# Relative-key attention: tables made in the projection, tile-contiguous terms, guard rows on GpSimd

### What does this kernel compute?

```python
q, k, v = proj(Wq, bq), proj(Wk, bk), proj(Wv, bv)      # (2, 16, 2048, 16)
idx = clip(pos[None, :] - pos[:, None], -20, 20) + 20
rk2, rv2 = rel_k[idx], rel_v[idx]
attn1 = einsum('bhqd,bhkd->bhqk', q, k)
attn2 = einsum('bhqd,qkd->bhqk', q, rk2)
attn  = softmax((attn1 + attn2) / sqrt(16), axis=-1)
w1 = einsum('bhqk,bhkd->bhqd', attn, v)
w2 = einsum('bhqk,qkd->bhqd', attn, rv2)
out = (w1 + w2).transpose(0, 2, 1, 3).reshape(B, S, E) @ Wo.T + bo
```

### Which lines change?

- The tables are built by the same operations in `project_qkv`, ahead of VectorE's loop there, from loads that follow the first load of the input; they stay in memory for `attention`. The relative-value table is built in place.
- The four heads are copied behind the last one by `attention`'s SyncE, between its first loads and its loop.
- `band` is laid out as (head, key tile, column) in place of (column, head, key tile): ScalarE writes it through a rearranged view of the accumulator, and VectorE's additions read consecutive columns.
- In the loop GpSimd makes both guard rows, with the rows' sign turned and the operands' ones turned to minus ones; the first pair is still made by ScalarE and VectorE.

```diff
@@ -60,10 +60,11 @@
-def project_qkv(nc, t, scratch):
+def project_qkv(nc, t, scratch, tables):
...
+    ktab, vtab, rvb = tables
@@ -85,7 +86,11 @@
...
-        v_out, pad_out = sem("v_out"), sem("pad_out")
+        v_out = sem("v_out")
+        rk, rkb, msk = sb("rk", [KS, TAB], F32), sb("rkb", [KS, 2], F32), sb("msk", [KS, 3], F32)
+        kf, kr = sb("kf", [KS, TAB], F32), sb("kr", [KS, TAB], F32)
+        kp = [sb(f"kp{i}", [KS, TAB], BF16) for i in range(3)]
+        tab_in, step = sem("tab_in"), sem("step")
@@ -109,6 +114,8 @@
...
+                for dst, name in ((rk, "rk"), (rkb, "rkb"), (msk, "msk"), (vtab, "rv"), (rvb, "rvb")):
+                    sp.dma_start(dst[:], t[name]).then_inc(tab_in, 16)
@@ -129,11 +136,6 @@
...
                 sp.wait_ge(v_out, 16 * B + ONE)
-                for dst in (qs, kh, kl):
-                    sp.dma_start(dst[:, NH * HD:NHP * HD], dst[:, 0:4 * HD]).then_inc(pad_out, 16)
-                sp.dma_start(vs[NH:NHP], vs[0:4]).then_inc(pad_out, 16)
-                sp.wait_ge(pad_out, 64 + ONE)
@@ -189,6 +191,33 @@
...
+                dve.wait_ge(tab_in, 80 + ONE)
+                n = 0
+                for l in range(2):
+                    dve.wait_ge(step, n + ONE)
+                    nc.vector.tensor_scalar(kf[:], rk[:], rkb[:, l:l + 1], None, ALU.subtract).then_inc(step, 1)
...
+                                                   op0=ALU.mult, op1=ALU.add).then_inc(step, 1)
+                    dve.wait_ge(step, n + 7 + ONE)
+                    nc.vector.scalar_tensor_tensor(out=ktab[l][:], in0=kp[2][:], scalar=msk[:, 2:3], in1=kr[:],
+                                                   op0=ALU.mult, op1=ALU.add).then_inc(step, 1)
+                    n += 8
+                for l, (a, b) in enumerate(((0, PAD), (PAD, W))):
+                    nc.vector.tensor_tensor(vtab[:, a:b, :], vtab[:, a:b, :],
+                                            rvb[:, l:l + 1, :].to_broadcast([P, b - a, HD]),
+                                            ALU.subtract).then_inc(step, 1)
...
@@ -232,7 +261,7 @@
...
-ZEROS = 2 + 3 * HEADS + 2
+ZEROS = 3 + 3 * HEADS + 2
@@ -275,75 +304,27 @@
...
-def attention(nc, t, scratch, outs):
+def attention(nc, t, scratch, tables, outs):
...
+    ktab, vtab, rvb = tables
...
-        ktab = [sb(f"ktab{l}", [KS, TAB], BF16) for l in range(2)]
-        vtab = sb("vtab", [P, W, HD], F32)
-        rvb = sb("rvb", [P, 2, HD], F32)
-        with ExitStack() as tctx:
-            tb = lambda n, s, d: tctx.enter_context(nc.sbuf_tensor("tab_" + n, s, d))
-            tsem = Semaphores(nc, tctx, "tab")
-            rk, rkb, msk = tb("rk", [KS, TAB], F32), tb("rkb", [KS, 2], F32), tb("msk", [KS, 3], F32)
-            kf, kr = tb("kf", [KS, TAB], F32), tb("kr", [KS, TAB], F32)
-            kp = [tb(f"kp{i}", [KS, TAB], BF16) for i in range(3)]
-            rv = tb("rv", [P, W, HD], F32)
-            tin, step = tsem("in"), tsem("step")
-            tsem.start()
-            with nc.Block() as block:
...
-                    for l, (a, b) in enumerate(((0, PAD), (PAD, W))):
-                        nc.vector.tensor_tensor(vtab[:, a:b, :], rv[:, a:b, :],
-                                                rvb[:, l:l + 1, :].to_broadcast([P, b - a, HD]),
-                                                ALU.subtract).then_inc(step, 1)
-                    dve.wait_ge(step, n + 2 + ONE)
...
         qband = sb("qband", [KS, 2, S + 2 * PAD], BF16)
-        band = [sb(f"band{i}", [P, W * 2 * KT], F32) for i in range(2)]
+        band = [sb(f"band{i}", [P, 2, KT, W], F32) for i in range(2)]
         allmax = sb("allmax", [P, HALF], F32)
+        nothing = sb("nothing", [1, 1], F32)
...
@@ -365,7 +346,7 @@
...
         o_out = [sem(f"o_out{i}") for i in range(2)]
-        rel_out = sem("rel_out")
+        rel_out, pad_out = sem("rel_out"), sem("pad_out")
@@ -446,6 +427,10 @@
...
+                for dst in (qs, kh, kl):
+                    sp.dma_start(dst[:, NH * HD:NHP * HD], dst[:, 0:4 * HD]).then_inc(pad_out, 16)
+                sp.dma_start(vs[NH:NHP], vs[0:4]).then_inc(pad_out, 16)
+                sp.wait_ge(pad_out, 64 + ONE)
...
@@ -611,16 +596,11 @@
...
                     act.wait_ge(item_rdy, n + 1 + ONE)
-                    nc.scalar.activation(band[0][:, w0 * 2 * KT:w1 * 2 * KT], item_acc[:, 0:(w1 - w0) * 2 * KT],
-                                         ACT.Copy).then_inc(item_act, 1)
-                def guard_high(n, j=None):
-                    act.wait_ge(all_max, (n + 1 if j is None else j * 2 * HEADS + n + 1) + ONE)
-                    if j is not None:
-                        act.wait_ge(guard_in[(n - 1) % 2], j * 32 * HEADS + 32 * ((n - 1) // 2 + 1) + ONE)
-                    nc.scalar.activation(ghi[:], allmax[0:1, :], ACT.Copy, scale=-1.0).then_inc(ghi_rdy, 1)
-                guard_high(0)
+                    nc.scalar.activation(band[0][:, :, :, w0:w1], item_acc[:, 0:(w1 - w0) * 2 * KT].rearrange(
+                        "p (w h t) -> p h t w", h=2, t=KT), ACT.Copy).then_inc(item_act, 1)
+                act.wait_ge(all_max, 1 + ONE)
+                nc.scalar.activation(ghi[:], allmax[0:1, :], ACT.Copy).then_inc(ghi_rdy, 1)
...
@@ -655,8 +635,8 @@
...
                             act.wait_ge(item_rdy, j * ITEMS + NB + n + 1 + ONE)
-                            nc.scalar.activation(band[(u // 2 + 1) % 2][:, w0 * 2 * KT:w1 * 2 * KT],
-                                                 item_acc[:, 0:(w1 - w0) * 2 * KT], ACT.Copy).then_inc(item_act, 1)
+                            nc.scalar.activation(band[(u // 2 + 1) % 2][:, :, :, w0:w1], item_acc[:, 0:(w1 - w0) * 2 * KT].rearrange(
+                                "p (w h t) -> p h t w", h=2, t=KT), ACT.Copy).then_inc(item_act, 1)
...
@@ -686,8 +666,6 @@
...
                             copy_item(f - 1)
-                        if kt == GUARD_LAG:
-                            guard_high(1 + n, j)
...
@@ -700,6 +678,7 @@
...
                 nc.gpsimd.memset(qband[:, :, PAD + S:S + 2 * PAD], 0.0).then_inc(zeroed, 1)
+                nc.gpsimd.memset(nothing[:], 0.0).then_inc(zeroed, 1)
...
@@ -710,7 +689,7 @@
...
                 for o in operands:
-                    nc.gpsimd.memset(o[GUARD:GUARD + 2, :], 1.0).then_inc(ones_set, 1)
+                    nc.gpsimd.memset(o[GUARD:GUARD + 2, :], -1.0).then_inc(ones_set, 1)
...
@@ -754,6 +733,16 @@
...
                             rvb[:, l:l + 1, :].to_broadcast([P, KT, HD]), ALU.add).then_inc((v_half, v_rdy)[l], 1)
+                def guard_rows(n, j):
+                    high_made = pool.to_reg(j * 2 * HEADS + n + 1 + ONE)
+                    copied = pool.to_reg(j * 32 * HEADS + 32 * ((n - 1) // 2 + 1) + ONE)
+                    reduced = pool.to_reg(j * 2 * HEADS + n + 1 + ONE)
+                    pool.wait_ge(all_max, reduced)
+                    pool.wait_ge(guard_in[(n - 1) % 2], copied)
+                    nc.gpsimd.tensor_tensor(ghi[:], allmax[0:1, :], nothing[:].to_broadcast([1, HALF]), ALU.add).then_inc(ghi_rdy, 1)
+                    pool.wait_ge(ghi_rdy, high_made)
+                    nc.gpsimd.tensor_tensor(glo[:], allmax[0:1, :], ghi[:], ALU.subtract).then_inc(glo_rdy, 1)
...
@@ -761,13 +750,15 @@
...
                         make_values(u + 1, j)
+                        guard_rows(1 + 2 * u, j)
                         all_reduce(2 + 2 * u, j, u + 1)
+                        guard_rows(2 + 2 * u, j)
...
                 def band_of(pair, hd, kt, w0, w1):
-                    return band[pair][:].rearrange("p (w h t) -> p w h t", h=2, t=KT)[:, w0:w1, hd, kt]
+                    return band[pair][:, hd, kt, w0:w1]
...
@@ -804,20 +795,16 @@
...
-                def guard_low(n, j=None):
-                    dve.wait_ge(ghi_rdy, (n + 1 if j is None else j * 2 * HEADS + n + 1) + ONE)
-                    if j is not None:
-                        dve.wait_ge(guard_in[(n - 1) % 2], j * 32 * HEADS + 32 * ((n - 1) // 2 + 1) + ONE)
-                    nc.vector.scalar_tensor_tensor(out=glo[:], in0=allmax[0:1, :], scalar=-1.0, in1=ghi[:],
-                                                   op0=ALU.mult, op1=ALU.subtract).then_inc(glo_rdy, 1)
+                def first_guard_low():
+                    dve.wait_ge(ghi_rdy, 1 + ONE)
+                    nc.vector.tensor_tensor(glo[:], allmax[0:1, :], ghi[:], ALU.subtract).then_inc(glo_rdy, 1)
...
                     if i == NC // 2 + 24:
-                        guard_low(0)
+                        first_guard_low()
...
@@ -846,9 +833,6 @@
...
                                           done - 1, j * 2 * HEADS + 2 * u + half + 1)
-                        n = 2 * u + half
-                        if kt == GUARD_LAG:
-                            guard_low(1 + n, j)
...
@@ -2280,8 +2264,12 @@
...
     inverse = dram("inverse_denominators", [NH, S], F32)
-    project_qkv(nc, t, scratch)
-    attention(nc, t, scratch, sums)
+    with ExitStack() as keep:
```

(21 more changed lines are left out.)

### What did one profiled run look like?

The page is one execution under the profiler, slowest core; times in us unless marked ns, Lnnn a source line. Parts: engine busy times, 40 slices in busy tenths (PEclk is TensorE's granted clock), DMA queues, the critical chain, the costliest instruction groups (busy, mean ns, idle before and its releaser), DMA issues. The chain is left out here.

```text
span 4517.8 us, 91024 instructions
## 1 busy us (share of the span) xinstructions
PE 3761.6 (83%) x30396; PEld 2187.4 (48%) x30396; DVE 2956.7 (65%) x5304; ACT 2129.2 (47%) x3073; POOL 572.0 (13%) x368
## 2 busy tenths in 40 slices
PE   7289999999999999999993669959969996499990
PEld 4134443443444344344441348838744543389990
DVE  6288888888888888888872634452345556347773
ACT  7046666666666666666650222222222232236662
POOL 0411111111111111111110000000000000233335
PEclk9589999999999999999996679989989997699995
DMA  6301111111111111111115010000000000326663
GB/s 221 119 25 28 31 37 28 35 37 28 32 30 37 26 37 37 29 31 31 37 27 159 10 63 28 19 19 1 0 21 0 0 0 0 135 97 225 233 212 119
DMA packets 188618, 257.77 MB, mean 57 GB/s; under 512 B 72169, under 2 KB 147785, under 8 KB 182409
## 3 DMA queue, kind: packets, MB, share of 16 engines
q1 hardware_dynamic: 170781, 173.84, 13.6%
q0 software_dynamic: 17376, 78.13, 5.0%
HBM read 196.40 MB, written 68.29 MB: 59 GB/s over the span
## 5 line engine op out<-in xcount | busy, mean ns | idle before, releaser
L799 DVE TENSOR_TENSOR att_kmax<-att_kmax,again 128x512 f32<-128x512 f32 x1980 | 1322.4, 683 | 172.6 <-PE again L485 157.6
L682 ACT ACTIVATE att_prob<-score 128x1024 f32<-128x1024 f32 x1024 | 1041.2, 1021 | 564.9 <-DVE score L831 397.4
L485 PE MATMUL again<-att_q,att_k 96*128 96x512 bf16 (+3 forms) x2508 | 840.5, 362 | 127.3 <-DVE att_kmax L799 72.9
L572 PE MATMUL oacc<-att_prob,att_v 128*32 128x256 f32 (+1 forms) x8704 | 662.1, 381 | 0.0
L485 PE MATMUL score<-att_q,att_k 128*128 128x512 bf16 (+3 forms) x2434 | 626.7, 352 | 25.6 <-issue 25.0
L485 PEld LDWEIGHTS again<-att_q,att_k 96*128 96x128 bf16 x2508 | 214.7, 97 | 772.5 <-DVE att_kmax L799 567.4
L572 PEld LDWEIGHTS oacc<-att_prob,att_v 128*32 128x32 f32 x8704 | 216.3, 109 | 333.8 <-issue 295.9
L736 POOL PARTITION_ALL_REDUCE att_allmax<-att_kmax x66 | 213.4, 3234 | 1224.6 <-DVE att_kmax L799 1218.7
L781 DVE TENSOR_TENSOR again<-again,att_band 128x147 f32<-128x147 f32 (+2 forms) x726 | 258.7, 356 | 136.8 <-PE again L485 134.6
L485 PEld LDWEIGHTS score<-att_q,att_k 128*128 128x128 bf16 x2434 | 225.8, 101 | 151.0 <-issue 31.2
L491 PE MATMUL item_acc<-att_qband,att_ktab 96*128 96x32 bf16 x2822 | 195.0, 236 | 84.5 <-DMA att_qband<-q_parts 77.6
(11 more groups left out here) (262 smaller groups left out, 6594.5 us busy)
## 6 DMA issues: line engine op xcount, KB each, us to landing
att_qband<-q_parts SPq DMA_DIRECT2D x216, 64.0 KB, 2.1
att_q<-q_parts SPq DMA_DIRECT2D x216, 64.0 KB, 2.2
att_k<-k_late SPq DMA_DIRECT2D x216, 64.0 KB, 2.2
att_k<-k_early SPq DMA_DIRECT2D x216, 64.0 KB, 2.2
slots<-in_blank SPq DMA_DIRECT2D x1, 9984.0 KB, 33.5
moe_xg<-slots SPq DMA_DIRECT2D x39, 256.0 KB, 2.9
results<-moe_y SPq DMA_DIRECT2D x39, 256.0 KB, 2.2
ffn_wb<-router_rows SPq DMA_DIRECT2D x64, 128.0 KB, 3.3
```

Of the source, the lines that this page charges most:

```text
L485: mm = nc.tensor.matmul(out[:, c - a:d - a], k[early][u][0:rows, kt * P:(kt + 1) * P], q[u][0:rows, c:d], start=True, stop=True)
L572: mm = nc.tensor.matmul(oacc[g * VC:(g + 1) * VC, a - g * QG:b - g * QG], v[u % 2][:, early, kt * VC:(kt + 1) * VC], prob[f % NPROB][:, a: ...
L682: nc.scalar.activation(prob[f % NPROB][:], score[f % 2][:], ACT.Exp, scale=0.25).then_inc(exp_done, 1)
L799: nc.vector.tensor_tensor(here, here, again[c][:], ALU.max).then_inc(again_read, 1)
```

### How fast was the old version?

| what | before |
|---|---|
| median of 3 executions | 4,520.89 us |
| the profiled execution: its own time, its span | 4,519.64 us, 4,517.8 us |
| mean granted TensorE clock | 0.912 of full |
| busy share of the span: PE, DVE, ACT, POOL | 83%, 65%, 47%, 13% |
| 300 to 1200 us, within the attention loop: PE, DVE, ACT, POOL busy of 900 us | 838.8, 760.7, 572.4, 106.9 us |

### What happened to the run time?

The kernel now needs 1.3% less time.

The changed kernel takes 4,459.75 us (median of 4 executions, 4,453.23 to 4,471.86) against 4,520.47 us (median of 4, one execution more than in the table before): a ratio of 0.987, 95% interval 0.9847 to 0.9893, so it is faster by some 61 us, 1.3%. The forecast was 4,412 us.

The account below looks back on a forecast made before the run. VectorE was taken to pace loop steps with relative-key terms, TensorE those without, after a gap of head copies and table building. Gains 42 + 60 + 50 less 45, about 107 us, gave 4,412 us, range 4,355 to 4,470.

Parts of the forecast that it names:

- The gap ahead of the loop: Before the attention loop: moving table building and the four heads' copies takes about 50 us off the path, net 42 gained.
- VectorE's first remainder: In the projection ahead of the loop: building tables first delays this operation, at 16.3 us in the trace, by 8 us.
- Consecutive terms for VectorE: Loop steps with relative-key terms: contiguous operands save some 90 ns an addition, 0.18 us a step; 60 us gained.
- The rows off VectorE and ScalarE: In the loop: the low guard row, 1,227 ns of VectorE 64 times, leaves it, ScalarE's part too; 50 us counted.
- The late rows: GpSimd makes guard rows after the values; in every second head TensorE waits some 3 us; 45 us lost.
- Two rows were estimated at 6 us: GpSimd's two guard-row operations of 1,024 columns, at the values' rate, would land near 1284 us; scores start at 1281.8.
- The way to slower that the prediction named: GpSimd's slow rows or 7.6 us per switch make each half wait 5 us, 64 times: 320 us, about 4,689; slower 0.06.

### Why was the prediction right in direction and 48 us too low?

The main cause of the outcome is a new wait. The parts of the change that make the kernel faster bring about 150 us; guard rows (the maxima that the score matmul subtracts) that GpSimd makes too late give 91 us of that back. With only the order of two calls on GpSimd changed, so that it makes the rows of a head's second half before the next head's values, the kernel took 4,369.14 us in place of 4,459.75.

- **The gap ahead of the loop, 42 us forecast: 36.5.** The accumulator is first emptied at 258.2 us, not 294.7. VectorE's first remainder moved from 16.3 to 23.5 us, so 7.2 us, against the 8 estimated. Not foreseen: TensorE waits 8.2 us for the guard rows in the middle of the first head. SyncE waits there for the four heads' copies before it starts the loop, and issues the rows' copy only at 249.4 us, 15.9 us after GpSimd had made them (231.4 + 2.1). The traffic of the four heads' copies runs to about 248 us. That SyncE's wait is the reason is read from the trace and was not tried.
- **Consecutive terms for VectorE, 60 us forecast: 64.5.** With the rows put back on ScalarE and VectorE the kernel took 4,424.33 us, and its loop, from the first to the last emptying of the accumulator, 2005.5 us against 2070.0 before the change; the two loops' programs differ by the layout alone (the last point below counts into this difference too). An addition costs (330 - 182)/147 = 1.0 ns a column beyond its fixed part, where it cost 1.65. The Trainium skill, "Vector Engine (DVE) Microarchitecture Reference", section 5.2, says that a port keeps its full rate only for runs of adjacent words, and gives 1.054 ns a column for contiguous operands and 1.73 for one source that hops 4 KiB at every element; the trace agrees in size, with hops of 128 bytes in place of 4 KiB.
- **The rows off VectorE and ScalarE, 50 us forecast: 47,** the loop with the rows on ScalarE and VectorE less that with them early on GpSimd (2005.5 - 1958.4). The loops are those of one execution each, and the executions of one kernel spread over 8 to 19 us: by the medians of the two kernels, 4,424.33 and 4,369.14 us, this part is 55 us.
- **The late rows, 45 us lost by forecast: 91.** This is the step that failed; its mechanism was right, its size was half of what was measured. "In every second head TensorE would wait some 3 us" had the mechanism: values first, rows after, copy too late. It counted the wait in 16 heads and nothing else. The waits themselves came out near the forecast: TensorE waited 24 times, 49.9 us, in three of the four heads of each pass, as the shorter halves moved the deadline forward (with the terms in their old layout, and so longer halves, it waited 18 times, 25.4 us). What the forecast put at nothing is the other 41 us (the changed kernel's loop less that with the rows early and the waits: 2049.2 - 1958.4 - 49.9), and they come of what follows a wait: 0.66 of the full clock over 10 us after a wait of 1.73 us, so part of it at 1.2 GHz, and 0.95 over the loop in place of 0.98. In the 10 us after each of the 24 waits the clock is below full 20 times, at 0.66 to 0.83; what is missing there adds up to 47 us of full clock (10 us times one less the clock, summed), enough for the 41. That the 41 us are all the clock's is by subtraction. The Trainium skill, "TensorE: Matmul & The Clock Gate", Part 1, "What's actually happening", has the default state as throttled and activity as what releases it; the trace agrees as far as it goes, with full speed before that wait and half of it for a part of the 10 us after; behind four of the 24 waits the clock stayed full.
- **GpSimd's own speed was not the trouble.** Two rows were estimated at 6 us and took 4.0 (1.88 and 2.13). What makes the rows late is what stands ahead of them. The values' load is issued at 1409.25 us, the values start 9.4 us later. With the rows moved first, the values start 2.2 us after their load's issue, and the rows 7.1 us after the reduction's end. GpSimd thus spends about 7 us ahead of its first operation after a reduction, and in the changed order that came after the load, on the path to the rows. The way to slower that the prediction named, 7.6 us more at each switch from a reduction and 5 us of waiting in each of 64 halves, had this idle time right (7.1 us on average with the rows first), but it is mostly off the path: in the loop TensorE waited in 24 halves, 2.1 us each on average.
- The sum of the parts, 36.5 + 64.5 + 47 - 91 and 2 us after the loop, is 59 us, and the two profiled spans differ by 59.3. The parts are stretches of the same traces, so they add up by the way they are taken, and that they do proves none of them.
- In part open: the first half of each pass got 1.0 to 1.6 us longer in every variant, the rows early or not, the layout new or old. The clock was lower there: in the seven such halves behind the first pass, what is missing of the full clock adds up to 30 us before the change and to 37 to 42 us in the other four kernels, so 1.0 to 1.7 us more a half. Why it was lower is not shown.

### What carries over to other kernels?

Work moved to an idle engine is free only if its result arrives in time: look at what that engine does ahead of it, and put the operation with a deadline before the one without. As the paced stages get faster, deadlines move earlier, so count the slack with the shorter steps, in every phase of the loop. A short wait of TensorE can cost about twice its length (here 91 us for 50 us of waits), as the matmuls after most of them run at the lower clock.

### What did the runs show of the hardware?

GpSimd idles some 7 us between a reduction over the partitions and the elementwise operation behind it, with nothing in the profile in between (445.2 us in 63 times, 8.3 at most, in the kernel with the rows first), and 5.7 to 6.5 us the other way, in the few cases where it waits for nothing else. In the kernel with the rows first, whose timeline follows, it is paid right behind the reduction, where nothing waits for it, and the values then start as their load lands:

```profile
1408.48 3.25 POOL L715 PARTITION_ALL_REDUCE att_allmax<-att_kmax  x1 [15.26 <-DVE att_kmax L790]
1418.81 1.88 POOL L743 TENSOR_TENSOR att_ghi<-att_allmax,att_nothing 1x1024 bf16<-1x1024 f32 x1 [7.09 <-issue]
1420.77 2.15 POOL L745 TENSOR_TENSOR att_glo<-att_allmax,att_ghi 1x1024 bf16<-1x1024 f32 x1
1426.61 1.54 POOL L732 TENSOR_TENSOR att_v<-att_vraw,rvb 128x256 f32<-128x256 f32 x2 [3.69 <-DMA att_vraw<-v_heads]
```

The Trainium skill, "GPSIMD Engine Reference", section 2.1, tells of an unseen load of about 6 us at the first call to freshly loaded code; no run here shows that this is its cause.
